# Perceiver layers on one core: the last third as a pipeline over batches

**Profiler page.** The page is one execution under the profiler, slowest core; times in us unless marked ns, Lnnn a source line. Parts: engine busy times, 40 slices in busy tenths (PEclk is TensorE's granted clock), DMA queues, the critical chain, the costliest instruction groups (busy, mean ns, idle before and its releaser), DMA issues. The chain is left out here.

```text
span 499.9 us, 11697 instructions
## 1 busy us (share of the span) xinstructions
PE 404.5 (81%) x4602; PEld 250.4 (50%) x4602; DVE 328.9 (66%) x739; ACT 257.7 (52%) x425; POOL 104.3 (21%) x176
## 2 busy tenths in 40 slices
PE   2998878676698898998999988877779983599996
PEld 1676656462245454555555555543434432356676
DVE  4547374757878788999899998513988864612221
ACT  1356263530156766887878777862346661144331
POOL 3134654361501010000001000001544301100000
PEclk9999899995559989999999999997989996599999
DMA  7987657538711335444446453000000000002210
GB/s 263 338 301 204 225 123 247 137 86 289 155 49 44 78 66 109 121 108 108 103 120 130 97 113 85 3 3 0 0 1 0 0 2 0 1 22 84 84 57 28
DMA packets 31073, 49.78 MB, mean 100 GB/s; under 512 B 6464, under 2 KB 20104, under 8 KB 29128
## 3 DMA queue, kind: packets, MB, share of 16 engines
q1 hardware_dynamic: 30464, 48.84, 35.8%
q10 hardware_dynamic: 432, 0.20, 0.2%
q0 software_dynamic: 128, 0.06, 0.1%
HBM read 36.97 MB, written 12.12 MB: 98 GB/s over the span
## 5 line engine op out<-in xcount | busy, mean ns | idle before, releaser
L1450 DVE TENSOR_REDUCE tC<-ps 128x1 f32<-128x512 f32 x256 | 161.0, 684 | 27.3 <-PE ps L1256 26.9
L1434 ACT ACTIVATE arena<-ps 128x1024 f32<-128x1024 f32 x128 | 129.6, 1024 | 36.8 <-PE ps L1285 33.4
L1302 PE MATMUL ps<-arena 128*9 128x128 f32 x2048 | 82.6, 279 | 8.8 <-ACT arena L1434 6.4
L1256 PE MATMUL ps<-arena 64*128 64x512 bf16 x256 | 67.4, 413 | 2.5 <-DVE tC L1450 2.4
L1285 PE MATMUL ps<-arena 64*128 64x128 bf16 x1024 | 58.0, 222 | 0.3 <-DVE arena L839 0.3
L1302 PEld LDWEIGHTS ps<-arena 128*9 128x9 f32 x2048 | 43.8, 91 | 26.6 <-ACT arena L1434 12.9
L1285 PEld LDWEIGHTS ps<-arena 64*128 64x128 bf16 x1024 | 41.3, 96 | 13.0 <-issue 3.1
L1994 ACT ACTIVATE arena<-ps,EC 128x512 f32<-128x512 f32 x32 | 22.0, 688 | 33.5 <-PE ps L1938 33.5
L1256 PEld LDWEIGHTS ps<-arena 64*128 64x128 bf16 x256 | 18.1, 94 | 38.1 <-issue 22.2
L2036 DVE SCALAR_TENSOR_TENSOR xN<-ps,small,xN 128x128 f32<-128x128 f32 x32 | 9.0, 345 | 41.2 <-PE ps L1947 41.2
L1548 POOL TENSOR_TENSOR tC<-tC 128x4 bf16<-128x4 f32 x16 | 3.4, 211 | 142.2 <-DVE tC L1454 142.2
(11 more groups left out here) (270 smaller groups left out, 581.3 us busy)
## 6 DMA issues: line engine op xcount, KB each, us to landing
k_parts_d<-arena SPq DMA_DIRECT2D x4, 1536.0 KB, 7.1
arena<-k_parts_d SPq DMA_DIRECT2D x32, 192.0 KB
v_units<-arena SPq DMA_DIRECT2D x4, 1152.0 KB, 9.5
arena<-v_units SPq DMA_DIRECT2D x16, 288.0 KB, 7.2
arena<-in_ctx_t SPq DMA_DIRECT2D x8, 512.0 KB, 6.1
arena<-in_ctx SPq DMA_DIRECT2D x8, 512.0 KB, 8.8
arena<-k_parts_d SPq DMA_DIRECT2D x32, 128.0 KB
arena<-in_w SPq DMA_DIRECT2D x16, 256.0 KB, 2.9
```

The lines of the kernel that those rows point to most:

```text
L1256: pe.matmul(bank(ring_bank("chunk", c)), q_of(n, 0)[rows, g_, :], k_slot[u][rows, g_, k_ * BANK:(k_ + 1) * BANK], start=True, stop=True).t ...
L1302: m = pe.matmul(ps[32 * h_:32 * h_ + PV_COLS, 6 * BANK:6 * BANK + 128], v_slot[u][:, kt * HQ * PV_COLS + h_ * PV_COLS:kt * HQ * PV_COLS + ...
L1434: act.activation(p_ring[k2 % 4], ps[:, 2 * BANK * (k2 % 2):2 * BANK * (k2 % 2) + 2 * BANK], ACT.Exp).then_inc(sem("exp1"), 1)
L1450: v.tensor_reduce(chunk_max[n % 2][:, at:at + 1], bank(ring_bank("chunk", c)), AX.X, ALU.max, negate=True).then_inc(sem("max_taken"), 1)
```

**Timings so far.**

| what | value |
|---|---|
| time, median of 3 (lowest to highest) | 501.04 us (500.85 to 502.86) |
| profiled execution: its own time, span | 501.68 us, 499.9 us |
| busy over the span: TensorE, VectorE, ScalarE, GpSimd | 404.5, 328.9, 257.7, 104.3 us |
| mean granted TensorE clock | 0.915 of full speed |
| 325 to 345 us: TensorE, VectorE, ScalarE busy | 13.0, 4.4, 8.8 us |
| 361 to 413 us (attention loop): TensorE, VectorE, ScalarE, GpSimd busy | 43.7, 42.8, 29.8, 16.7 us |
| 413 to 435 us: TensorE, VectorE busy, granted clock | 8.3, 13.6 us, 0.55 |
| 435 to 500 us (experts): TensorE, VectorE, ScalarE busy, granted clock | 59.9, 14.0, 22.0 us, 0.97 |

**Computes.**

```python
x = x + _L1_xattn_ref(_layernorm(x), ctx_1024, ...)      # fourth block
# fifth block, hs = _layernorm(x)
q = _heads(hs @ Wq.T + bq); k = _heads(hs @ Wk.T + bk); v = _heads(hs @ Wv.T + bv)
scores = jnp.einsum('bhqd,bhkd->bhqk', q, k) * SCALE
eq = _heads(hs @ Weq.T + beq); ek = _heads(hs @ Wek.T + bek)
decay = jnp.exp(-DECAY * jnp.abs(pos[:, None] - pos[None, :]))
esc = jnp.einsum('bhqd,bhkd->bhqk', eq, ek) * (1.0 / math.sqrt(HD)) * decay
attn = jax.nn.softmax(scores + ENT * esc, axis=-1)
amps = jax.nn.sigmoid(hs @ amp_w.T + amp_b); phases = jnp.tanh(hs @ ph_w.T + ph_b) * math.pi
sup = jnp.einsum('bhsd,hod->bhso', v, mix_w) + mix_b[None, :, None, :]
mixed = v + SUP * a * jnp.cos(p) * sup + SUP * a * jnp.sin(p) * jnp.roll(sup, 1, axis=-1)
ctx = jnp.einsum('bhqk,bhkd->bhqd', attn, mixed)
x = x + _layernorm(hs + ctx @ Wo.T + bo) * ln_g + ln_b
# sixth block, on x1 = _layernorm(x): 8 experts, 128 -> 512 -> 128, one chosen for each row
eid = jnp.argmax(x1 @ centroids.T, axis=-1); alpha = jax.nn.sigmoid(<x1, centroids[eid]>)
xln = _layernorm(x1) * ln_g[eid] + ln_b[eid]
ffn = sum over e of onehot_e * (relu(xln @ w1[e] + b1[e]) @ w2[e] + b2[e])
x = x + x1 + alpha * ffn
```

**Change tried.** The fourth block hands over batches 0 to 2 as one group: they are turned, projected, normalized and projected to queries and keys within steps 116 to 127 of 128, in the ring of PSUM banks that the cross attention uses. Batch 3 follows inside the fifth block's loop. The masked key copies now hold, for a batch, four copies in which each block of 32 rows keeps one head; scores are products over 32 rows, two in different row blocks one after the other. The loop goes by pairs of groups (8 pairs), with the maximum subtracted by GpSimd, so that ScalarE exponentiates a group at once. Each batch is projected and normalized on its own while later ones are in the loop. The experts run in two passes over batches 0 and 1, then 2 and 3, all weights loaded as the cross attention frees its key buffers, and the end of batches 2 and 3 is interleaved with the first pass. Each pass stores its half of the output. In the excerpt below, functions whose names begin with g_ or t_ serve a batch group or a batch; those not shown do what their counterparts of before do, on fewer batches.

```diff
...
+        def head_masks_dve(v):
+            v.tensor_reduce(mask4, const("head_mask")[:, 0:H].rearrange("p (j h) -> p h j", h=4), AX.X, ALU.add
+                            ).then_inc(sem_of("w_mask4"), 1)
+            v.wait_ge(*step("w_mask4", 1))
+            v.tensor_scalar(bek4, mask4, col("L1a_bek"), None, ALU.mult).then_inc(sem_of("w_bek4"), 1)
...
+        TAIL_STEPS = [("g_ot", 116), ("g_y", 117), ("g_xt", 121), ("q", 122), ("eq", 123), ("k", 124), ("ek", 125),
+                      ("g_vt", 126), ("g_vn", 126), ("g_amp", 127)]
...
+        def tail_pe(pe, N):
+            if N == TAIL_AT["g_ot"]:
+                g_turn_out_pe(pe, 0)
+            if N == TAIL_AT["g_y"]:
+                g_out_pe(pe, 0)
+            if N == TAIL_AT["g_xt"]:
+                g_turn_pe(pe, 0)
+            for i_, kind in enumerate(PROJ):
+                if N == TAIL_AT[kind]:
+                    g_project_pe(pe, 0, i_)
+            if N == TAIL_AT["g_vt"]:
+                g_values_turned_pe(pe, 0)
+            if N == TAIL_AT["g_vn"]:
+                g_values_pe(pe, 0)
+            if N == TAIL_AT["g_amp"]:
+                g_amp_pe(pe, 0)
...
-            transpose4_pe(pe, b3(o_all), 0, (sem("o1_norm"), ALL_UNITS), sem("o1_all_t"))
-            pe.wait_ge(sem("o1_T"), 1)
-            for b in range(B):
-                m = pe.matmul(bank(1, 128, 128 * b), o_T[:, 128 * b:128 * b + 128], mat("L1x_o"), start=True, stop=True)
-            m.then_inc(sem("y1"), 1)
...
+        def e_scores_pe(pe, k):
+            b = k // 2
+            g = 0 if b < GROUPED[0][1] else 1
+            if k % 2 == 0:
+                pe.wait_ge(*at("g_eq", g))
+                pe.wait_ge(sem("g_ekx"), 4 * g + 4)
+            after(pe, "c_dec", 2 * k)
+            for i_ in range(2):
+                rows = slice(32 * (2 * (k % 2) + i_), 32 * (2 * (k % 2) + i_) + 32)
+                pe.matmul(bank(E_AT + i_), of(eq2T, b)[rows], ekx_v[rows, b, :, :].rearrange("p h k -> p (h k)"),
+                          start=True, stop=True).then_inc(sem("c_e"), 1)
...
+        def g_keys_dve(v, g):
+            lo, hi, n, _ = span(g)
+            v.wait_ge(*at("g_proj", g, 3 if g == 0 else 4))
+            v.wait_ge(*step("w_mask4", 1))
+            for h_ in range(4):
+                v.tensor_scalar(kx_v[:, lo:hi, h_, :], b3(g_slot("k", g, n, 2 * S)), col("L1a_bk"), mask4[:, h_:h_ + 1],
+                                ALU.add, ALU.mult).then_inc(line("g_kx"), 1)
...
+            e_scores_pe(pe, 0)
+            s_scores_pe(pe, 0)
+            pe.wait_ge(sem("pv_copied"), ALL_UNITS)
+            for j in range(4):
+                pe.matmul(bank(V_AT_BANK, 128, 128 * j), zeros, zeros, start=True, stop=True)
+            g_sup_pe(pe, 0)
+            for k in range(PAIRS + 1):
+                if k > 0:
+                    turn_p_pe(pe, 2 * k - 2)
+                if k + 1 < PAIRS:
+                    e_scores_pe(pe, k + 1)
+                if k == 0:
+                    g_turn_out_pe(pe, 1)
+                if k == 2:
+                    g_turn_pe(pe, 1)
+                if k == 4:
+                    t_turn_norm_pe(pe, 0)
+                if k == 6:
+                    t_turn_norm_pe(pe, 1)
+                if k == 8:
+                    t_turn_norm_pe(pe, 2)
+                if k > 0:
+                    turn_p_pe(pe, 2 * k - 1)
+                if k + 1 < PAIRS:
+                    s_scores_pe(pe, k + 1)
+                if k == 0:
+                    g_out_pe(pe, 1)
+                if k == 3:
+                    t_turn_out_pe(pe, 0)
+                if k == 5:
+                    t_turn_out_pe(pe, 1)
+                if k == 6:
+                    t_project_pe(pe, 1)
+                if k == 7:
+                    t_turn_out_pe(pe, 2)
+                if k > 0:
+                    values2_pe(pe, 2 * k - 2)
+                    values2_pe(pe, 2 * k - 1)
+                if k == 2:
+                    for i_ in range(4):
+                        g_project_pe(pe, 1, i_)
+                if k == 3:
+                    g_values_turned_pe(pe, 1)
+                    g_values_pe(pe, 1)
+                    g_amp_pe(pe, 1)
+                if k == 4:
+                    t_project_pe(pe, 0)
+                    g_sup_pe(pe, 1)
+                if k == 7:
+                    t_turn_x_pe(pe, 0)
+            t_turn_x_pe(pe, 1)
+            d_aff_pe(pe, 0)
+            t_project_pe(pe, 2)
...
+        def decays_dve(v, k):
+            for n in (2 * k, 2 * k + 1):
+                v.wait_ge(sem("c_e"), n + 1)
+                after(v, "c_sum", n - 1)
+                v.tensor_tensor(b3(e_dec[:, (n % 2) * BANK:(n % 2 + 1) * BANK]), b3(bank(E_AT + n % 2)),
+                                bc_mid(const("decay"), 4), ALU.mult).then_inc(sem("c_dec"), 1)
...
+        def sums_dve(v, k):
+            for n in (2 * k, 2 * k + 1):
+                v.wait_ge(sem("c_s"), n + 1)
+                v.wait_ge(sem("c_dec"), n + 1)
+                after(v, "c_exp", n - 3)
+                v.tensor_tensor(s_sum[:, (n % 4) * BANK:(n % 4 + 1) * BANK], bank(S_AT + n % 2),
+                                e_dec[:, (n % 2) * BANK:(n % 2 + 1) * BANK], ALU.add).then_inc(sem("c_sum"), 1)
...
+        def maxima_dve(v, k):
+            for n in (2 * k, 2 * k + 1):
+                v.wait_ge(sem("c_sum"), n + 1)
+                after(v, "c_sub", n - 7)
+                v.tensor_reduce(neg_max2[:, 4 * (n % 8):4 * (n % 8) + 4], b3(s_sum[:, (n % 4) * BANK:(n % 4 + 1) * BANK]),
+                                AX.X, ALU.max, negate=True).then_inc(sem("c_max"), 1)
...
+        def subtracts_pool(g, k):
+            for n in (2 * k, 2 * k + 1):
+                g.wait_ge(sem("c_max"), n + 1)
+                ss = b3(s_sum[:, (n % 4) * BANK:(n % 4 + 1) * BANK])
+                g.tensor_tensor(ss, ss, bc_in(neg_max2[:, 4 * (n % 8):4 * (n % 8) + 4], 128), ALU.add).then_inc(sem("c_sub"), 1)
...
+        def exps2_act(act, n):
+            act.wait_ge(sem("c_sub"), n + 1)
+            after(act, "c_pt", n - 3)
+            act.activation(p2[:, (n % 4) * BANK:(n % 4 + 1) * BANK], s_sum[:, (n % 4) * BANK:(n % 4 + 1) * BANK], ACT.Exp
+                           ).then_inc(sem("c_exp"), 1)
...
+            g_angles_dve(v, 0)
+            for k in range(PAIRS):
+                decays_dve(v, k)
+                if k == 5:
+                    g_angles_dve(v, 1)
+                if k == 0:
+                    g_sup_dve(v, 0)
+                if k == 1:
+                    g_new_dve(v, 1)
+                if k == 3:
+                    g_queries_dve(v, 1)
+                    g_keys_dve(v, 1)
+                if k == 4:
+                    g_values_dve(v, 1)
+                if k == 5:
+                    t_out_norm_dve(v, 0)
+                if k == 6:
+                    t_sums4_dve(v, 0)
+                if k == 7:
+                    t_norm4_dve(v, 0)
+                    t_out_norm_dve(v, 1)
+                sums_dve(v, k)
+                if k == 0:
+                    g_coefs_dve(v, 0)
+                if k == 5:
+                    g_coefs_dve(v, 1)
+                maxima_dve(v, k)
+                if k == 1:
+                    g_norm_dve(v, 1)
+                if k == 3:
+                    t_norm_dve(v, 0)
+                if k == 4:
+                    t_res_dve(v, 0)
+                    g_sup_dve(v, 1)
+                if k == 5:
+                    t_norm_dve(v, 1)
+                if k == 6:
+                    t_res_dve(v, 1)
+                if k == 7:
+                    t_sums4_dve(v, 1)
+                    t_norm_dve(v, 2)
+            t_norm4_dve(v, 1)
...
+        def g_mix_pool(g, i_):
+            lo, hi, n, cols_ = span(i_)
+            g.wait_ge(*at("g_csin", i_))
+            g.wait_ge(*at("g_s2", i_))
+            g.tensor_tensor(by_head(sup_b[:, cols_]), by_head(sup_b[:, cols_]),
+                            bc_in(c_sin[:, lo:hi, :].rearrange("p b h -> p (b h)"), HD), ALU.mult).then_inc(line("g_t2"), 1)
+            g.wait_ge(*at("g_ccos", i_))
+            g.tensor_tensor(by_head(sup_a[:, cols_]), by_head(sup_a[:, cols_]),
+                            bc_in(c_cos[:, lo:hi, :].rearrange("p b h -> p (b h)"), HD), ALU.mult).then_inc(line("g_t1"), 1)
+            g.wait_ge(*at("g_t1", i_))
+            g.tensor_tensor(sup_a[:, cols_], sup_a[:, cols_], sup_b[:, cols_], ALU.add).then_inc(line("g_t3"), 1)
+            g.wait_ge(*at("g_t3", i_))
+            g.wait_ge(*at("g_vb", i_))
+            g.wait_ge(sem("mix_one"), 1)
+            g.tensor_tensor(mix_v[:, lo:hi, :, 0:HD].rearrange("p b h d -> p (b h) d"), by_head(sup_a[:, cols_]),
+                            by_head(vb_n[:, cols_]), ALU.add).then_inc(line("g_mixed"), 1)
...
+        def t_res_dve(v, b):
+            v.wait_ge(*at("t_proj", b))
+            v.wait_ge(*at("g_xbo", 0 if b < GROUPED[0][1] else 1))
```

(231 more changed lines are left out.)

889 lines of the change are left out of this document (439 added, 450 removed).

**After the run.** New time over old: 0.989, so faster.

The changed kernel takes 495.96 us (median of 4, 493.16 to 497.92) against 501.02; the ratio is 0.989 (95% interval 0.984 to 0.994). A ratio is taken over the executions of each kernel that lie within 1.5% of its fastest. The profiled execution took 497.92 us, its span is 496.1 us. It is faster, but by 5 us where 34 were forecast.

What follows compares the result with a forecast made beforehand. It took VectorE to hold the loop mostly, its length staying near 50 us: scores near 340, loop end about 391, experts some 6 us later, 65 us for them to 462, store to 466, time 467 us; range 457 to 481.

Steps and rivals of the forecast that it cites:

- start to the first scores: End of the cross attention: preparing batches 0 to 2 inside its last steps adds 7 us, so scores start near 340 us.
- the loop and its hand-over to the experts: Fifth block's attention loop: stays near 50 us, ends at about 391 us, and the experts begin some 6 us later.
- experts to the last accumulation: Two expert passes: same products as before, 56 us, taken as 65 with small matmuls and in-order waits, ending at 462 us.
- from there to the end of the span: After the experts, at 462 us: the final store brings the span to about 466 us.
- the loop stays near 50 us because VectorE holds it: Fifth block's loop: VectorE loses 12.9 us of key copies and gains about 14 us of small operations, so length stays.
- 33 and 14 us: VectorE in the loop: 33 us for three kept operations in each of 16 groups, about 14 us of added small operations.
- GpSimd's part: In the loop: subtracting the maximum on GpSimd lengthens the chain of one pair, which the pipeline should hide.
- The hand-over out of the cross attention: Last steps of the cross attention, nearly full on TensorE: preparing batches 0 to 2 there adds 7 us to their end.
- The two expert passes: Experts: two passes do the same products as before, 3.44 plus 3.57 us for each of 8 experts, 56 us.

**Why the prediction was wrong.**

The direction was right, the size was not: 467 us was forecast with a range of 457 to 481, and 496 were measured, 5 us under the kernel before. The main cause is TensorE's clock. In the fifth block's loop it was granted at half (1.2 GHz) from 346 to 428 us, where the old kernel ran its loop near full clock (0.94 over 361 to 413 us, 1.00 from 376 to 408). The forecast had no term for TensorE in the loop, though it had been busy for 43.7 of the old loop's 52 us, VectorE for 42.8; and it never asked whether the new products, over 32 of TensorE's 128 rows, would keep the clock.

Term by term, on the span of the profiled execution:

| stretch | forecast, us | measured, us |
|---|---|---|
| start to the first scores | 340 | 336.0 |
| the loop and its hand-over to the experts | 57 | 88.2 |
| experts to the last accumulation | 65 | 69.6 |
| from there to the end of the span | 4 | 2.3 |

**The step that failed: the loop stays near 50 us because VectorE holds it.** VectorE's work was sized well, 33 and 14 us against 44.2 us measured over the loop, but VectorE did not hold the loop, which took 88.2 us with its hand-over where 57 were forecast. TensorE was busy for 69.3 of 88 us, at a mean clock of 0.56. Turning four exponentials took 1.04 us (0.65 in the old loop at full clock), the eight value products of a pair 0.97 (0.55 where a later run had the clock).

**Rows, not the occupied share, kept the clock down.** The old kernel's products over 128 rows brought the clock back 7 us after it had fallen in the same kind of wait (340 to 347 us). With the changed kernel's score products widened to 128 rows and nothing else altered, the clock came back too (1.00 from 380 to 405 us, TensorE busy for 18.2 of 25 us), and the time was 485.0 us. With products over 32 rows forced one after the other, so that TensorE was busy for 23.0 of the same 25 us, the clock stayed at 0.50 and the time was 519.4 us; there it first fell with no wait at all, 2 us into these products. Both runs compute other scores than the reference; with the 32-row products kept, the output right and a product over 128 rows added ahead of each two, the clock came back as well (1.00 from 380 to 405 us, 492.9 us). These are single executions, but the clocks differ by a factor of two. The Trainium skill (TensorE: Matmul & The Clock Gate, section What's actually happening) says that the gate follows how busy TensorE has been; busy as this profile counts it does not decide here, since TensorE was busy for 8.00 of 8 us at 0.50.

**What the half clock cost.** The four timed executions of the changed kernel span 4.8 us, from 493.16 us at a mean clock of 0.885 to 497.92 at 0.873; by these clocks and their spans (491.3 and 496.1 us) that is 126 us at half clock in place of 113, or 0.37 us lost for each. The four executions with batch 3's keys made later give nearly the same, 0.38 (479.98 us at 0.910 to 489.81 at 0.885). For the 82 us at half clock in the loop this gives about 30 us, an estimate, and the loop overran by 31. With 128 rows 20 us were left at half clock, so the same price gives back 23; but two such products take 1.72 us where two over 32 rows take 1.06 side by side at full clock, 16 times 0.66 or 11 us more, and 11 us were measured as the gain, near the 12 that this leaves. That the clock accounts for the whole 31 us stays an estimate: no run had the loop at full clock throughout on products over 32 rows, and the executions may differ in their clock outside the loop.

**What let it fall, and a second cause.** The forecast gave GpSimd's part as hidden in the pipeline. At the loop's start it was not: TensorE stood still from 343.8 to 347.9 us until GpSimd had made the mixed values and the first subtraction, and the clock fell in that wait. Filling the wait with products over 128 rows put the fall off by 10 us and left 55 us at half clock (489.9 us). In mid-loop batch 3's projections, queries and keys stood in every engine's order so that VectorE waited 6.15 us for TensorE, ScalarE 6.36 for VectorE and TensorE 4.57 for ScalarE; one pair took 19.7 us. With those keys made later and by VectorE alone, the pair took 11.9 us and the kernel 485.6 us (ratio 0.962 to the old one, 0.954 to 0.970). With 128 rows as well it took 481.6 us, 3.4 less than with the rows alone. So removing this wait was worth about 10 us beside the low clock. Most of that came through the clock: the time at half in the loop went from 82 us to 55, 10 us by the price above. What the wait costs at full clock is at most some 3 us and not clear of noise: the 481.6 and 485.0 us are single executions on two chips, and each is 18.3 us under the kernel before on its chip.

**What held.** The hand-over out of the cross attention was cheaper than forecast: 2.4 us in place of 7. The two expert passes cost what the old one did, 1.73 + 1.78 us for each half; they began at half clock, which made the first hidden products 3.41 us and is 1.7 of the 4.6 us by which the experts overran; the rest was not traced. Between the last value products of the cross attention and the first turned exponentials lie 12.6 us in place of 28, and the 21 us between the old loop and its experts are gone; the slow loop took back most of that, and the experts begin only 11 us sooner, at 424.2 in place of 435.3 us.

**What to carry to other kernels.**

Before a product is split into 32-row blocks to save TensorE time, look at the granted clock around it: two products side by side took 1.06 us in place of 1.72 at full clock, and 2.01 once the clock was at half, so the split lost more than it saved here: with all 128 rows the kernel took 485.0 us in place of 496.0. When a stage is made into a pipeline over batches, read each engine's program order at the hand-over of the last batch: three engines in turn, each waiting for the next one's newest item, is a stop of the whole loop. A duration taken from the old trace holds only at the clock at which it was measured.

**What the runs showed of the hardware.**

A TensorE at half clock for 82 us, busy for most of it, was not expected. Products over 32 rows left the clock at 0.50 even at 23.0 busy us of 25, and products over 128 rows kept it at 1.00 at 18.2 of 25. The clock can fall without a wait: with two 32-row products forced one after the other it went from 1.00 to 0.50 at 336.3 us, TensorE busy without a break since 334. This is not a strict rule of rows: with batch 3's keys made later the clock came back at about 369 us in the 32-row loop, behind 3 us of products over 128 rows without a wait, and fell again at 379; in the changed kernel a like stretch from 388.3 to 391.7 us did not bring it back. What exactly decides stays open.

Row blocks do run side by side: two products of 32 rows and 512 columns took 1.06 us at full clock and 2.01 at half, against 1.72 and 3.4 for two over 128 rows. Forced into the same 32 rows, two took 3.70 us at half clock. Side by side two gain 1.6 times here at full clock. The Trainium skill (TensorE: Matmul & The Clock Gate, section Measured speedup vs the span model) gives 3.07 times for four row tiles; no run here has four.
